# Attention with eight slots of mask rows; in the scan B and C's products in one piece, the first tap read from PSUM, and the absolute value ahead of the relu

### What is the reference?

```python
# block 0: linear attention (scores without a T x T matrix) and a FiLM block
xn = layernorm(x, norm_scale, norm_bias)
q, k, v = xn @ Wq + bq, xn @ Wk + bk, xn @ Wv + bv
k = where(mask == 1, -inf, k);  v = where(mask == 1, 0, v)      # mask [128, 64], one value a token
q, k, v = split into 16 heads of 16
q = softmax(q, axis=-1);  k = softmax(k, axis=time)
y = einsum('bhtd,bhed->bhte', q, einsum('bhse,bhsd->bhed', k, v))
h = layernorm(y, ...) * (1 + scale(cond)) + shift(cond)
x = x + silu(h) @ film_out_W + film_out_b
# block 1: a selective scan (Mamba), DI, DS, DTR, DC = 512, 16, 64, 4, steps in the order `perm`
h = (layernorm(x, gamma, beta) * (1 + scale(cond)) + shift(cond))[:, perm]
xm, z = split(h @ W_in)
xm = silu(causal depthwise conv of 4 taps(xm) + conv_b)
dtr, Bm, Cm = split(xm @ W_xp, [64, 16, 16])
dt = softplus(dtr @ W_dt + b_dt);  A = -exp(A_log)
for t in 64 steps:
    S = S * exp(dt_t[:, :, None] * A) + (dt_t * x_t)[:, :, None] * B_t[:, None, :]   # [128, 512, 16]
    y_t = einsum('bds,bs->bd', S, C_t)
y = ((y + xm * D_param) * silu(z)) @ W_out
out = x + gate(cond) * y[:, perm]          # x is [128, 64, 256], all fp32
```

### What does the change do?

The ring of mask rows in the attention gets eight slots for four. In the scan the B and C products of all four blocks are issued in one slot (20) and not in two (20 and 21), and their copy by ScalarE comes one slot sooner. The first tap of the convolution reads the side bank in PSUM, not the copy in SBUF that was just written from it, and the side bank is released after it; the semaphore between copy and first tap goes away. The absolute value of the softplus is computed ahead of the relu, with a semaphore of its own, and the exponential that needs it comes behind the relu.

```diff
--- before.py
+++ after.py
@@ -51,7 +51,7 @@
 EPS = 1e-5
 XRING = 10
 AHEAD = 2
-MRING = 4
+MRING = 8
 STAGES = 11
 X_STAGE, Y_STAGE, X1_STAGE = 1, 5, 8
 FIN = 8
@@ -268,7 +268,7 @@
         s_carried = sem("conv_carry_copied")
         s_tapmul = sem("conv_tap_products_gpsimd")
         s_tapadd = sem("conv_taps_added_gpsimd")
-        s_tap0 = sem("conv_first_tap")
+        s_abs = sem("softplus_abs")
         s_xs, s_zs = sem("xs_ready"), sem("zs_ready")
         s_softexp, s_dt = sem("softplus_steps"), sem("dt_ready")
         s_dtxT = sem("dt_times_x")
@@ -308,7 +308,7 @@
             return tuple(start + s for s in slots)
 
         SLOTS = {"dtr": at(B1, 13, 14), "out1": at(B3, 9, 10, 11), "dt0": at(B1, 18), "z0": at(B1, 16, 17),
-                 "bcT": at(B1, 20, 21), "dt1": at(B1, 23), "bc": at(B1, 24, 25), "z1": at(B1, 28, 29),
+                 "bcT": at(B1, 20), "dt1": at(B1, 23), "bc": at(B1, 24, 25), "z1": at(B1, 28, 29),
                  "dt2": at(B1, 27), "z2": at(B1, 32, 33), "dt3": at(B1, 31), "z3": at(B1, 35, 36),
                  "h0": at(0, 38), "h1": at(0, 39), "u0": at(0, 43, 44), "u1": at(0, 46, 48), "u2": at(0, 50, 52),
                  "u3": at(0, 54, 55), "out0": at(B2, 60, 61, 63),
@@ -630,7 +630,7 @@
                 x = xs[k % 2][:, m, :]
                 if step == 0:
                     if j == 0:
-                        gp.wait_ge(s_tap0, k * CB + m + 1)
+                        moved(gp, k, f"u{m}")
                     reached(gp, s_tapadd, done)
                     apart(gp)
                     gp.tensor_scalar(tap[:, :], raw[:, m, j * P:j * P + TOK], taps[:, m, j:j + 1], 1.0,
@@ -771,7 +771,7 @@
                         mm = pe.matmul(side[g * DTR:(g + 1) * DTR, :], w_xp[:, m, 0:DTR], x[:, m, :],
                                        start=(piece == 0), stop=(piece == pieces - 1), skip_group_check=True)
                 elif kind == "bcT":
-                    for g in (2 * piece, 2 * piece + 1):
+                    for g in range(CB):
                         mm = pe.matmul(side[g * 2 * DS:(g + 1) * 2 * DS, :], w_xp[:, g, DTR:DTR + 2 * DS],
                                        x[:, g, :], start=True, stop=True, tile_position=(0, g * 2 * DS))
                 elif kind == "bc":
@@ -846,7 +846,11 @@
                         act.wait_ge(s_carry0, b + 1)
                     elif b == 0:
                         act.wait_ge(s_carried, max(k, 1))
-                    ins = act.activation(raw[:, b, (TAPS - 1) * P:], side[:, :], ACT.Copy)
+                    act.activation(raw[:, b, (TAPS - 1) * P:], side[:, :], ACT.Copy)
+                    if b == 0:
+                        reached(act, s_skip, (k - 1) * T)
+                    ins = act.activation(xs[k % 2][:, b, :], side[:, :], ACT.Identity,
+                                         scale=taps[:, b, TAPS - 1:TAPS], bias=conv_bias[:, b:b + 1])
                 elif kind == "dtr":
                     ins = act.activation(dtrT[:, :], side[:, :], ACT.Copy)
                 elif kind == "bcT":
@@ -857,19 +861,11 @@
                 elif kind == "dt":
                     if b == 0:
                         reached(act, s_decay, (k - 1) * BLOCKS * GROUP * CB)
-                    act.activation(dtT[k % 2][:, b, :], side[:, :], ACT.Relu, bias=dt_bias[:, b:b + 1])
-                    ins = act.activation(tmp[:, b, :], side[:, :], ACT.Abs, bias=dt_bias[:, b:b + 1])
+                    act.activation(tmp[:, b, :], side[:, :], ACT.Abs, bias=dt_bias[:, b:b + 1]).then_inc(s_abs, 1)
+                    ins = act.activation(dtT[k % 2][:, b, :], side[:, :], ACT.Relu, bias=dt_bias[:, b:b + 1])
                 ins.then_inc(s_side_moved[side_turn(k, job)[0]], 1)
-                if kind == "u":
-
-                    moved(act, k, job)
-                    if b == 0:
-                        reached(act, s_skip, (k - 1) * T)
-                    act.activation(xs[k % 2][:, b, :], raw[:, b, (TAPS - 1) * P:], ACT.Identity,
-                                   scale=taps[:, b, TAPS - 1:TAPS], bias=conv_bias[:, b:b + 1]).then_inc(s_tap0, 1)
                 if kind == "dt":
-
-                    moved(act, k, job)
+                    act.wait_ge(s_abs, k * CB + b + 1)
                     act.activation(tmp[:, b, :], tmp[:, b, :], ACT.Exp, scale=-1.0).then_inc(s_softexp, 1)
 
             def scale_state(c, i):
@@ -1044,7 +1040,7 @@
             def first_taps(k, m, s_added):
 
                 x = xs[k][:, m, :]
-                ve.wait_ge(s_tap0, k * CB + m + 1)
+                moved(ve, k, f"u{m}")
                 for j in range(TAPS - 1):
                     done = m * (TAPS - 1) + j
                     reached(ve, s_added, done)
@@ -1064,11 +1060,10 @@
                     ve.tensor_copy(zs[k][:, b, :], side[:, :]).then_inc(s_z0, 1)
                 else:
                     ve.wait_ge(s_carry0, b + 1)
-                    ve.tensor_copy(raw[:, b, (TAPS - 1) * P:], side[:, :])\
+                    ve.tensor_copy(raw[:, b, (TAPS - 1) * P:], side[:, :])
+                    ve.tensor_scalar(xs[k][:, b, :], side[:, :], taps[:, b, TAPS - 1:TAPS],
+                                     conv_bias[:, b:b + 1], ALU.mult, ALU.add)\
                         .then_inc(s_side_moved[side_turn(k, job)[0]], 1)
-                    moved(ve, k, job)
-                    ve.tensor_scalar(xs[k][:, b, :], raw[:, b, (TAPS - 1) * P:], taps[:, b, TAPS - 1:TAPS],
-                                     conv_bias[:, b:b + 1], ALU.mult, ALU.add).then_inc(s_tap0, 1)
 
             def first_softplus():
 
```

### Where does the old version spend its time?

How to read it: one execution, slowest core, us unless ns; L and a number is a source line. 1 busy time by engine, 2 the same in 40 slices (tenths; PEclk the granted TensorE clock), 3 DMA queues, 4 the chain that set the end, 5 groups by cost and what they waited for, 6 DMA issues and landing times. The chain is left out here.

```text
span 1965.2 us, 43163 instructions
## 1 busy us (share of the span) xinstructions
PE 1834.1 (93%) x12641; PEld 1426.2 (73%) x12641; DVE 1803.8 (92%) x3561; ACT 1732.2 (88%) x4073; POOL 1659.0 (84%) x1867
## 2 busy tenths in 40 slices
PE   6999999996899999999999999999999999999973
PEld 4666666663578878787878888787878888787873
DVE  4999999994899999999999999999999999999997
ACT  3777777773999999999999999999999999999981
POOL 3677777785689999999999999999999999998681
PEclk8999999998999999999999999999999999999997
DMA  6122222212000000000000000000000000001274
GB/s 173 54 76 73 71 76 67 77 56 75 1 12 12 12 12 18 7 17 18 12 12 12 12 12 17 7 18 18 12 12 12 12 12 12 12 7 50 66 230 182
DMA packets 71482, 80.82 MB, mean 41 GB/s; under 512 B 12243, under 2 KB 63699, under 8 KB 69204
## 3 DMA queue, kind: packets, MB, share of 16 engines
q1 hardware_dynamic: 69024, 70.67, 11.4%
q10 hardware_dynamic: 2228, 7.41, 1.0%
HBM read 44.46 MB, written 33.59 MB: 40 GB/s over the span
## 5 line engine op out<-in xcount | busy, mean ns | idle before, releaser
L832 ACT ACTIVATE decay<-dtT,decay_rate 128x256 f32<-128x256 f32 x2048 | 870.9, 498 | 0.5
L708 PE MATMUL bank<-ident,decay 128*128 128x128 f32 x4096 | 612.6, 273 | 30.3 <-DVE state L980 12.6
L723 PEld LDWEIGHTS bank<-ident,scaled 128*128 128x128 f32 x3496 | 414.5, 141 | 182.2 <-issue 136.1
L708 PEld LDWEIGHTS bank<-ident,decay 128*128 128x128 f32 x4096 | 478.5, 142 | 87.9 <-issue 47.0
L723 PE MATMUL bank<-ident,scaled 128*128 128x128 f32 x3496 | 529.6, 274 | 1.1 <-POOL scaled L616 0.2
L970 DVE TENSOR_TENSOR bank<-bank,fresh 128x512 f32<-128x512 f32 x512 | 336.8, 689 | 32.7 <-PE bank L708 31.6
L970 DVE TENSOR_TENSOR bank<-bank,state 128x512 f32<-128x512 f32 x512 | 337.1, 690 | 24.3 <-PE bank L708 24.3
L980 DVE SCALAR_TENSOR_TENSOR fresh<-dtx,bc,bank 128x512 f32<-128x512 f32 x512 | 356.9, 737 | 0.0
L980 DVE SCALAR_TENSOR_TENSOR state<-dtx,bc,bank 128x512 f32<-128x512 f32 x512 | 356.9, 737 | 0.0
L616 POOL TENSOR_SCALAR scaled<-state,bc 128x512 f32<-128x512 f32 x378 | 260.0, 694 | 63.8 <-DVE state L980 39.2
L616 POOL TENSOR_SCALAR scaled<-fresh,bc 128x512 f32<-128x512 f32 x381 | 263.6, 694 | 34.7 <-DVE fresh L980 22.4
(11 more groups left out here) (164 smaller groups left out, 3172.2 us busy)
## 6 DMA issues: line engine op xcount, KB each, us to landing
xt<-in_x_dram SPq DMA_DIRECT2D x64, 128.0 KB, 2.6
resid<-x SPq DMA_DIRECT2D x64, 128.0 KB, 2.6
normed<-xh SPq DMA_DIRECT2D x64, 128.0 KB, 2.8
fin_r<-resid SPq DMA_DIRECT2D x8, 1024.0 KB, 4.9
xg<-normed SPq DMA_DIRECT2D x60, 128.0 KB, 2.1
ssm_out<-yo SPq DMA_DIRECT2D x30, 256.0 KB, 2.0
tap_bcT<-ssm_out SPq DMA_DIRECT2D x44, 128.0 KB, 2.3
mneg<-mask_rows SPq DMA_DIRECT2D x64, 64.0 KB, 2.8
```

What stands on the lines that cost most here:

```text
L708: mm = pe.transpose(dec_bank[i % DECAY_BANKS][:, m * P:(m + 1) * P], decay[:, i // BLOCK % 2, n % GROUP, m, t % HALF * P:(t % HALF + 1) * ...
L723: mm = pe.matmul(y_bank[t % HALF][:, m * P:(m + 1) * P], scaled[:, i % RING, m * P:(m + 1) * P], ident[:, :], is_transpose=True, start=Fal ...
L832: act.activation(decay[:, block % 2, e // CB, m, :], dtT[c % 2][:, m, half * HTOK:(half + 1) * HTOK], ACT.Exp, scale=decay_rate[:, m, n:n ...
```

### How long did it take before?

| what | value |
|---|---|
| time, median of 3 runs | 1968.82 us (1967.66 to 1969.59) |
| profiled execution, its time / its span | 1967.15 us / 1965.2 us |
| TensorE matmul, busy share | 93% |
| VectorE, busy share | 92% |
| ScalarE, busy share | 88% |
| GpSimd, busy share | 84% |
| mean granted TensorE clock | 0.986 |

### What was predicted before the run?

It took each scan chunk, about 88 us, to be paced by TensorE's queue with ScalarE's exponentials just behind. Overlapping savings gave 0.8 us a chunk, 12 us, and the attention nothing: 1957.5 us, range 1948 to 1967 us.

### What happened to the run time?

The kernel now needs 1.6% less time.

The changed kernel takes 1938.41 us, median of 4 runs (1935.06 to 1939.16), against 1969.2 us before; the ratio is 0.9842, 95% interval 0.9825 to 0.9859.

What follows compares the result with a forecast made beforehand.

Steps and rivals of the forecast that it cites:

- the attention's eight mask slots: Attention: mask transfers wait in the queue for VectorE, but VectorE waits once, 5.9 us, for a mask; gain nothing.
- TensorE's queue paces the scan: Scan: B and C products four side by side take one 1.05 us piece, removing about 1.0 us a chunk, 15.8 us.
- ScalarE's saving: Scan: first tap and reordered absolute value free 1.5 us a chunk, 22 us of ScalarE, mattering only where late decays hold transposes.
- The sum of the scan: Scan: TensorE's and ScalarE's savings overlap and shrink where VectorE becomes the limit; taken as 0.8 us a chunk, 12 us.
- The feared slowdowns: Scan: four blocks' products run serially, or longer-held side banks delay TensorE: 0.5 us a chunk more, about 1976 us; chance 0.05.

### Why was the prediction wrong: a store held in the attention was left out, and the scan's gain was set too low?

**What the 31 us are made of.** About 11 to 14 us come from the attention, where stores no longer stand behind a waiting mask transfer. 17.7 us come from the scan, measured from the first to the last start of a decay activation: 10.7 us with the four B and C products issued together alone (1409.0 to 1398.3 us), 2.1 us with ScalarE's two changes alone, and 4.9 us more when both are there.

**Main cause of the miss.** The forecast took nothing for the attention's eight mask slots. It argued that VectorE waits only once for a mask (5.9 us at the start), so that sooner masks bring nothing. That sentence was true and the conclusion false: it asked who waits for the mask's data, and not what stands behind the mask's transfer in the queue. With the slots alone raised from four to eight the kernel took 1953.29 us where the kernel before took 1967.6 us beside it, 14 us and almost half of the whole gain; in the trace it lies ahead of the scan, where the first decay starts 12.8 us sooner (494.4 against 507.2 us; 505.2 to 510.0 us in the five traces where the store is still held). With the scan's 17.7 us alone the time would have been about 1951 us, an estimate from 1968.8 us, and inside the stated range of 1948 to 1967 us. The mechanism: SyncE's queue issues in order; each mask transfer waited for VectorE's read of the slot four tiles back (267.2 us of waits in 58); the store of the normalised rows xh stood behind it and left 8.7 us (median) after its data were ready, 3.4 us after the change; GpSimd's next use of that buffer waited for the landing, about 1 us in each of 51 tiles, 53.9 us in all; and TensorE's waits for GpSimd's y rows were 30.3 us in 58, and 19.8 us in 32 after the change. The 53.9 us did not all become time: 28 us came back as GpSimd's waits for VectorE (27.9 to 55.9 us), and what paces the attention now is not shown. With four slots kept and only the mask's transfer put behind the stores, the kernel took 1954.96 us, so it is the place in the queue and not the depth of the ring.

The Trainium skill, "DMA: Bandwidth & Descriptors", section "Anatomy of one DMA — SWDGE (gpsimd) path", says that DMA engines do not wait on semaphores and that any such wait happens on the issuing sequencer before dispatch. By that rule, a transfer that waits would keep all behind it in its list; the trace agrees, with the store issued 0.43 us after the mask's transfer, at 311.00 us, for a row done by 302.2 us.

**TensorE's queue paces the scan: borne out, with a smaller yield.** The step said that a piece of 1.05 us a chunk leaves the queue that VectorE waits for. Four 32-column products took 1.07 us together where two took 1.05 us, and with this part alone the scan fell by 10.7 us, from 1409.0 to 1398.3 us, two thirds of the 15.8 us removed. The copy of the result, one slot sooner, has no share in the one trace that tells: with the copy put back, the scan took 1397.9 us. The Trainium skill, "TensorE: Matmul & The Clock Gate", section "Part 3: Packing small matmuls — row/col tiling", says that small products in different tiles of the array run side by side; here 1.07 us for four against 1.05 us for two agrees.

**ScalarE's saving: the size was right, the reason half.** The forecast was 1.1 us for copy and first tap and 0.58 us from relu to exponential; starts show 1.14 and 0.57 us. Most of the first saving is the gap between two passes that depended on each other: the tap now starts 0.48 us after the copy, 0.62 us before. The tap itself holds ScalarE a little shorter when it reads PSUM, 0.66 us to the next start for 0.72 us. Its recorded length does not settle this: 815 ns on average from SBUF, 777 ns from PSUM with ScalarE's changes alone, 824 ns in the whole change.

**The sum of the scan: mis-sized.** The forecast took 0.8 us a chunk, 12 us; it measured 17.7 us. (12 us off the 1968.8 us before give 1956.8 us; the stated 1957.5 us is 0.7 us above its own sum.) The forecast treated the two savings as overlapping, so that they would share a gain. They don't share, they enable each other: ScalarE's two changes alone give 2.1 us of scan and a time that is the same (ratio 0.9994, 0.9985 to 1.0004), the products alone 10.7 us, together 17.7 us, 4.9 us more than the sum. The waits show where. With ScalarE's changes alone, ScalarE waits more for its inputs (22.6 us for the taps, 13.4 before), and VectorE waits for transposes 2.2 us less (53.2 to 51.0 us in 560 to 1800 us). With the products issued together alone, TensorE's matmuls wait 5.7 us for side banks that ScalarE has yet to clear, 0.3 us before. ScalarE's changes on top take these waits away, and VectorE's waits for transposes fall by 7.2 us (47.7 to 40.5 us) while the scan falls by 7.0 us. TensorE's waits for VectorE's state fall too, from 8.2 to 1.5 us. So freed side banks are a likely part of the reason that ScalarE's time becomes worth more; no run isolates them. The gain does not show as shorter waits for decays: TensorE's matmuls wait for them 4.9 us in the kernel after, and not at all in that stretch with the products alone.

**The feared slowdowns did not come.** The products of four blocks did not run one behind another (1.07 us for the four). The side banks, held longer by the first tap, cost nothing that shows: in 560 to 1800 us the profile shows no wait for the first tap, and VectorE waits at most 0.8 us for a transpose, 1.2 us before.

### What carries over to other kernels?

Before calling a transfer's wait harmless, look at what is queued behind it: a load that waits for a ring slot holds every store after it, and the bill comes on another engine as idle time whose releaser the profile may not name. A large idle group marked "issue" ahead of an instruction that waits for a DMA's completion is a lead to follow in the timeline, buffer by buffer. Where several in-order lists are near full, price a change first against the fullest list; here savings on the second gave 2.1 us alone and 7.0 us behind one on the first, so two changes gave more than their sum.

### What did the runs show of the hardware?

The recorded length of an activation is not the time that it holds ScalarE. Over the whole scan decays average 539 ns in the kernel after and 498 ns before, yet ten in a row take 4.00 us from the first start to the next instruction in both. Before, then after:

```profile
838.06 4.09 ACT L832 ACTIVATE decay<-dtT,decay_rate 128x256 f32<-128x256 f32 x10
842.06 0.59 ACT L849 ACTIVATE raw<-bank 128x512 f32<-128x512 f32 x1
```

```profile
822.85 4.16 ACT L832 ACTIVATE decay<-dtT,decay_rate 128x256 f32<-128x256 f32 x10
826.85 0.64 ACT L849 ACTIVATE raw<-bank 128x512 f32<-128x512 f32 x1
```

So ScalarE's cost is read from starts. Why the records lengthen is open: they do so in the kernels with changes to ScalarE's list (512 ns on average with these alone, 509 ns with the absolute value first and the products in one piece) and not in those without (498 ns with the products in one piece alone, and with the mask's transfer behind the stores).
